# Other places for routing, probability copies and the ninth gated unit in a pipelined transformer layer

## The diff under test

ScalarE takes the copies of probabilities 1, 2, 6 and 7 and makes them before the slot's exponentials; VectorE makes copy 5 at the start of slot 7. The maximum of the router's logits moves to the end of slot 6, before the gated unit, and softmax and selection move from slot 8 to slot 7. VectorE's `stat2` moves ahead of the gated unit of slot 6, and the last part of quantisation behind the addition of V's bias. High part 0 is made by ScalarE right behind the router's exponentials; high and low part 8 move from slot 4 to slot 3. One small copy becomes a maximum of a tile with itself.

```diff
+ACT_COPIES = (1, 2, 6, 7)
...
-                        if 1 <= n <= UNITS and not (t == 8 and e is not None):
+                        if 1 <= n <= UNITS and n - 1 != 8 and not (t == 8 and e is not None):
                             low_part(g, n - 1)
...
                         rstd(f, mean3, GS, mv3, ve3, rs3, var3, rstd3, 1, slice(0, GS))
+                    if c is not None and t == 3:
+                        low_part(c, 8)
                     if p is not None and t == 3:
                         residual(p, odd)
...
                                            bias=lmax[:, s:s + 1], accum_out=esum[:, s:s + 1]).then_inc(r_exp, 1)
+                        high_part(f, 0)
...
+                    if a is not None and t - 2 in ACT_COPIES:
+                        keep_pT(act.copy, act, a, t - 2)
                     if a is not None and t < STEPS:
                         exps(a, t)
-                    if a is not None and t in (8, 9):
-                        keep_pT(act.copy, act, a, t - 2)
...
+                    if c is not None and t == 3:
+                        high_part(c, 8)
...
-                        if 1 <= n <= UNITS:
+                        if 1 <= n <= UNITS and n - 1 not in (0, 8,):
                             high_part(g, n - 1)
...
-                dve.tensor_copy(top[:, :, TOP_K:8], strike[:]).then_inc(route, 1)
+                dve.tensor_tensor(top[:, :, TOP_K:8], strike[:], strike[:], ALU.max).then_inc(route, 1)
...
+                    if a is not None and t == 7:
+                        keep_pT(dve.tensor_copy, dve, a, 5)
                     if f is not None and t == 7:
-                        dve.wait_ge(l_done, at(f, 1, 1))
-                        dve.tensor_reduce(lmax[:], ...).then_inc(l_max, 1)
+                        route_softmax(f)
                     if a is not None and t < STEPS:
                         max_of(a, t)
...
-                    if a is not None and 2 <= t < 8:
+                    if a is not None and 2 <= t < 2 + STEPS and t != 7 and t - 2 not in ACT_COPIES:
                         keep_pT(dve.tensor_copy, dve, a, t - 2)
...
-                    if f is not None and t == 8:
-                        route_softmax(f)
+                    if f is not None and t == 7:
                         route_choose(f)
-                    if has_next(e) and t == 11:
-                        quantise(e + 1, 2)
...
+                    if has_next(e) and t == 11:
+                        quantise(e + 1, 2)
+                    if e is not None and t == 6:
+                        stat2(e)
+                    if f is not None and t == 6:
+                        dve.wait_ge(l_done, at(f, 1, 1))
+                        dve.tensor_reduce(lmax[:], ...).then_inc(l_max, 1)
                     for g, n in ffn_steps(t, f, c):
                         if n < UNITS:
                             gated(g, n)
...
-                    if e is not None and t == 6:
-                        stat2(e)
```

More of the change, by code:

```diff
@@ L779, in step @@
                 for t in range(SLOTS):
+                    if a is not None and t == 7:
+                        keep_pT(dve.tensor_copy, dve, a, 5)
                     if f is not None and t == 7:
-                        dve.wait_ge(l_done, at(f, 1, 1))
-                        dve.tensor_reduce(lmax[:], b_m[:, GT:2 * GT].rearrange("p (s n) -> p s n", s=GS)[:, :, 0:E],
-                                          AX.X, ALU.max, negate=True).then_inc(l_max, 1)
+                        route_softmax(f)
                     if a is not None and t < STEPS:
@@ L847, in step @@
                                           bv_s[:].unsqueeze(1).broadcast_to([P, GS, D]), ALU.add).then_inc(v_ready, 1)
+                    if has_next(e) and t == 11:
[4 more added lines that the diff above has]
+                        dve.wait_ge(l_done, at(f, 1, 1))
+                        dve.tensor_reduce(lmax[:], b_m[:, GT:2 * GT].rearrange("p (s n) -> p s n", s=GS)[:, :, 0:E],
+                                          AX.X, ALU.max, negate=True).then_inc(l_max, 1)
                     for g, n in ffn_steps(t, f, c):
```

## The program it belongs to

```python
h = tok(x)                                   # dequantised rows + positions, LayerNorm
h = h + attn(_layernorm(h))                  # softmax(q k^T / 4, causal) + 1e-9, times v, Wo
scores = softmax(x @ router_w)               # x is _layernorm(h)
topk_w, topk_idx = top_k(scores, 6)
y = sum over picked experts of topk_w * ((silu(x @ w_gate) * (x @ w_up)) @ w_down)
y = y + (silu(x @ ws_gate) * (x @ ws_up)) @ ws_down
h = h + y
```

## Where the time went without the edit

| what | value |
|---|---|
| time, median of three | 3347.35 us (3345.62 to 3350.45) |
| the profiled execution: time, span | 3344.09 us, 3342.3 us |
| TensorE busy | 2767.3 us (83%) |
| VectorE busy | 2394.1 us (72%) |
| ScalarE busy | 1863.0 us (56%) |
| GpSimd busy | 1604.7 us (48%) |
| chain that ended last | TensorE 28%, VectorE 24%, issue 15%, ScalarE 15%, GpSimd 10% |

### One profiled run, no edit

The page is one execution under the profiler, slowest core; times in us unless marked ns, Lnnn a source line. Parts: engine busy times, 40 slices in busy tenths (PEclk is TensorE's granted clock), DMA queues, the critical chain, the costliest instruction groups (busy, mean ns, idle before and its releaser), DMA issues.

```text
span 3342.3 us, 72590 instructions
## 1 busy us (share of the span) xinstructions
PE 2767.3 (83%) x24834; PEld 2520.2 (75%) x24834; DVE 2394.1 (72%) x5565; ACT 1863.0 (56%) x7110; POOL 1604.7 (48%) x2326
## 2 busy tenths in 40 slices
PE   0006999899989998999899989998999898889998
PEld 0005888888888888888888888888888888888887
DVE  8986776777677767776777677767776776677764
ACT  1005666566656665666566656665666565666664
POOL 3014555555555555555555555555555554555443
PEclk9998999999999999999999999999999999999999
DMA  8745233323332333233323332333233323332330
GB/s 304 241 152 105 55 77 63 75 57 74 66 72 58 74 67 71 60 72 67 71 60 71 67 71 59 73 67 71 60 72 67 71 61 69 63 74 58 74 58 11
DMA packets 217165, 263.70 MB, mean 79 GB/s; under 512 B 16480, under 2 KB 205152, under 8 KB 216800
## 3 DMA queue, kind: packets, MB, share of 16 engines
q1 hardware_dynamic: 200864, 236.07, 32.8%
q0 software_dynamic: 6144, 16.79, 1.8%
q10 hardware_dynamic: 9792, 6.24, 0.7%
HBM read 175.14 MB, written 83.89 MB: 78 GB/s over the span
## 4 chain that ended last, share of the span: by engine, by line
PE 28%; DVE 24%; issue 15%; ACT 15%; POOL 10%; DMA 1%; POOLq 0%; SPq 0%; DVEq 0%; ACTq 0%
ACT early L516 7%; DVE late L738 4%; DVE nm L703 4%; PE b_g L900 4%; DVE late L690 3%; PE b_g L902 3%; PE b_g L901 3%; POOL late L368 3%; POOL late L419 3%; ACT late L534 3%; PE b_y L900 2%; PE b_ct L955 2%; ACT hh_hi L529 2%; DVE late L754 2%; PE b_m L991 2%
## 5 line engine op out<-in xcount | busy, mean ns | idle before, releaser
L516 ACT ACTIVATE early<-b_s,nm 128x128 f32<-128x128 f32 x2048 | 723.6, 365 | 355.5 <-DVE nm L703 351.1
L423 POOL TENSOR_TENSOR hh_lo<-late,hh_hi 128x256 fp32r<-128x256 f32 x640 | 478.1, 747 | 628.3 <-ACT hh_hi L529 628.1
L738 DVE SCALAR_TENSOR_TENSOR late<-late,b_g 128x256 f32<-128x256 f32 x640 | 267.8, 418 | 701.0 <-ACT late L534 700.9
L900 PE MATMUL b_g<-z2T_hi,gu_w_hi 128*128 128x256 f32 x2560 | 767.1, 300 | 0.0
L901 PE MATMUL b_g<-z2T_lo,gu_w_hi 128*128 128x256 f32 x2560 | 721.0, 282 | 0.0
L902 PE MATMUL b_g<-z2T_hi,gu_w_lo 128*128 128x256 f32 x2560 | 720.0, 281 | 0.0
L419 POOL TENSOR_TENSOR late<-late 128x256 f32<-128x256 f32 x512 | 381.9, 746 | 517.1 <-DVE late L754 297.8
L900 PEld LDWEIGHTS b_g<-z2T_hi,gu_w_hi 128*128 128x128 f32 x2560 | 482.8, 189 | 26.4 <-issue 24.8
L901 PEld LDWEIGHTS b_g<-z2T_lo,gu_w_hi 128*128 128x128 f32 x2560 | 483.8, 189 | 0.0
L902 PEld LDWEIGHTS b_g<-z2T_hi,gu_w_lo 128*128 128x128 f32 x2560 | 482.5, 188 | 0.0
L937 PE MATMUL b_pt<-ident_f,early 128*128 128x128 f32 x2048 | 312.9, 275 | 126.5 <-DVE late L282 75.6
(11 more groups left out here) (163 smaller groups left out, 6695.3 us busy)
## 6 DMA issues: line engine op xcount, KB each, us to landing
early<-in_table SPq DMA_DIRECT2D x58, 866.5 KB, 4.4
k_st<-k_rows SPq DMA_DIRECT2D x384, 128.0 KB, 4.8
q_st<-q_rows SPq DMA_DIRECT2D x192, 256.0 KB, 7.6
k_rows<-early SPq DMA_DIRECT2D x64, 512.0 KB, 2.9
q_rows<-qT SPq DMA_DIRECT2D x64, 512.0 KB
out<-late SPq DMA_DIRECT2D x64, 256.0 KB, 2.5
late<-in_table,gi POOLq DMA_INDIRECT x128, 3.0
late<-in_down ACTq DMA_DIRECT2D x1, 1024.0 KB, 12.9
```

Source lines behind the costliest of these rows:

```text
L423: pool.tensor_tensor(hh[1][:, u % HBUF, :], hw[:, u % 2, :], hh[0][:, u % HBUF, :].bitcast(F32), ALU.subtract).then_inc(h_lo, 1)
L516: act.activation(pr[:, q % PRS, j, :], b_s[q % 2][:, SEQ * j:SEQ * j + SEQ], ACT.Exp, bias=nm[:, q, j:j + 1], accum_out=sm[:, s, hd:hd + 1 ...
L738: dve.scalar_tensor_tensor(ga[:, u % 2, :], tn[:, u % 2, :], 1.0, b_g[u % 2][:, 0:GT], ALU.add, ALU.mult).then_inc(a_done, 1)
L900: pe.matmul(dst, lhs[0], rhs[0], start=start, stop=False, **kw)
```

## Timing with the edit

The kernel now needs 5.9% less time.

| kernel | median | range | ratio to before, 95% interval |
|---|---|---|---|
| before | 3347.39 us | 3345.62 to 3350.45 | |
| after | 3148.57 us | 3147.91 to 3150.30 | 0.9406 [0.939, 0.9422] |

The account below looks back on a forecast made before the run. No engine is full throughout; a chain of waits from TensorE to VectorE, ScalarE and GpSimd bounds the kernel. 1.3 + 0.6 = 1.9 us per step, 122 us over 64 steps, cut to about 67 us: 3280 us, range 3210 to 3350.

Parts of the forecast that it names:

- routing is the clearest hand-over: TensorE's transpose of the routing weights: weights about 2 us earlier, removing a 1.3 us wait per step.
- the later place of the second gated unit and of the eighth exponentials: Both come later, behind selection and behind a copy and the softmax; each has a slot of slack until TensorE needs them.
- V's addition: V's bias addition no longer behind the last part of quantisation: the 0.6 us wait of z's transposes can go.
- GpSimd's root bounds the first stretch: Slots 2 to 4: chain runs through GpSimd to the normalisation; moved copies and ninth unit's parts do not shorten it.
- The prediction's way to a slower kernel: ScalarE, waiting for transposes before exponential blocks four and five, delays the score chain 0.5 us per step: about 3380 us; slower 0.16.
- the copy wait: TensorE's 1.2 us wait for a VectorE copy of probabilities may shrink as two copies move to ScalarE; little counted.
- that half would be taken back: Of 122 us, somewhat over half, about 67 us, expected; the GpSimd stretch and later eighth exponentials take some back.

## Looking back

### Why the prediction was right in its direction and too high in its time

**The main cause.** The kernel took 3347.4 us before and 3148.6 after, 3.2 us less in each pipeline step of 47.7 us. VectorE's queue in slots 6 to 8 set when TensorE got two things: copy 5 of the probabilities (copies count from 0), for which it waited 1.2 us, and the routing weights, for which it waited 1.3 us. The change puts statistics and the logits' maximum into time in which VectorE stood waiting for a tanh (3.15 us before), so the copy and the selection both come earlier: the weights are ready 32.7 us into the step in place of 35.9, and TensorE waits for neither. Moving the routing alone gave 3264.8 us, 82 of the 199 us, so it is not the whole. All the rest without the routing gave 3352.3 us, no gain, but that is not the worth of the rest: TensorE's clock fell behind the wait for the weights in 10 of the 12 steps read, at some 1.4 us each, and the two steps without a fall were 1.1 us shorter than before. With the routing moved too, the rest gives the other 116 us, 1.9 us per step.

**Right: routing is the clearest hand-over.** The prediction expected the 1.3 us wait for the weights to go because they would come about 2 us earlier. They came 3.1 us earlier, and the wait went (1.48 us of TensorE's time); moved alone, the routing gave the 1.3 us per step that the prediction put on it (82 us over some 63 steps). The prediction took the later place of the second gated unit and of the eighth exponentials for covered by slack; TensorE stood idle before the gated units' first matmuls for 4.3 us in the whole span, under 0.1 us per step.

**Right: V's addition.** The prediction gave 0.6 us per step to putting it ahead of quantisation. TensorE's stretch before z (the transposes in slot 12) became 0.46 us shorter, and with quantisation first again the kernel took 3183.7 us, 35 us more, which is some 0.55 us per step.

**Right: GpSimd's root bounds the first stretch.** The prediction held that the moved copies and the ninth gated unit would shorten nothing in slots 2 to 4, where the chain runs through GpSimd's reciprocal root to the normalised rows. These rows come 20.5 us into the step before and 20.7 after. With the first two copies back on VectorE and the ninth unit's parts back in slot 4 the kernel took 3151.4 us: together, these two parts of the change are worth nothing. That run can't tell whether one gains what the other loses, but TensorE only exchanged a wait before transpose 2 for one of about the same size before the normalised rows (0.6 against 0.8 us). The prediction's way to a slower kernel, ScalarE held up in slots 3 and 4 by copies that wait for transposes, would have cost 0.5 us per step; this run shows no such loss. The 0.15 us by which the first stretch grew goes with the place of quantisation: with quantisation first again the rows came at 20.5 us.

**Wrong: the copy wait.** The prediction said "I count little of it", because it took the 1.2 us wait for a VectorE copy to lie in slots 2 to 4, where the chain runs through GpSimd. It lay in slot 8, before transpose 6: the copy named there is copy 5, which stood behind the gated unit, the statistics and two maxima. The waits for a copy in slots 4 and 6 were others, of 0.5 and 0.2 us. The term that the prediction left out of its sum was worth 1.36 us per step, nearly as much as the routing, and what took it away was VectorE's order and not the copies moved to ScalarE (1 and 2; it made 6 and 7 before, too): with those two back on VectorE the kernel took 3151.4 us, the time of the change. The statistics' place counts most in it: behind the gated unit again, they cost 39 us (3187.2 us); the copy's place behind the score maximum costs 23 us (3171.3 us).

**Wrong: that half would be taken back.** The prediction cut its sum to "somewhat over half". It kept 67 of 122 us, because the GpSimd stretch and the later exponentials of the eighth score block were to take some back. With the missed term the sum is 1.3 + 0.6 + 1.2 = 3.1 us per step, and 3.2 was measured. The stretch up to the normalised rows gave back only 0.15 us, and behind the later exponentials no loss is seen (the stretch from transpose 6 to transpose 7 is 3.37 us before and 3.33 after).

**What hides the worth of each part.** Two waits in series behind one queue are not two independent terms. With copy 5 early and the weights late, TensorE reached transpose 6 some 1.2 us earlier, but its wait for the weights grew from 1.3 to 2.2 us, and it was past them only 0.35 us earlier than before. Undoing the parts one at a time costs 204 us (routing), 39 (statistics), 35 (quantisation), 23 (copy 5) and 3 (copies 1 and 2 with the ninth unit), 303 together, more than the 199 that there are; an estimated 70 of the 204 are the clock's.

**Not settled.** The weights came 1.1 us earlier than the 2 us that the prediction gave them. No run separates the shorter queue from the effect that GpSimd has on the selection's small operations (below). By the rows of one step that effect is small: the two searches for the largest values, the small copy and the cast became 0.08, 0.36 and 0.18 us shorter, and the multiplication ahead of them 0.41 longer, an estimated 0.2 us in all. The new place of the first unit's high part and the maximum in place of the small copy were undone in no run.

### What to carry to other kernels

Find for every wait of the bounding engine the slot where it stands and the instruction instance that releases it, before any of it is set aside; one source line can be eight copies with eight different queues in front of them. Where two waits of one engine stand in series and hang on the same queue, move the last of them first, since an earlier one saves little while the later one stands (here 0.35 of 1.2 us). Short work that isn't urgent belongs in the idle time ahead of a late input, not behind it.

### What the runs showed of the hardware

**A longer wait also took the clock.** With the routing put back, TensorE stood 2.2 us before the weights; about 0.6 us after it went on its granted clock fell to 0.50, the 1.2 GHz level, and came back to full about 3 us later; 10 of 12 steps had it, at some 1.4 us each. In the other two the same wait, 2.15 and 2.19 us, left the clock at 1.00, so the length of the wait alone does not decide it, and what does is not shown. Before the change, behind a wait of 1.3 us at the same place, the granted clock stayed at 1.00 in the windows read. The mean granted clock of the runs says the same: 0.995 before, 0.993 after, 0.968 with the routing put back. The steps without a fall are 2.1 us longer than after the change, an estimated 134 us over 63 steps; the other 70 us of the 204 that this run lost are the clock's. The Trainium skill, on the page "TensorE: Matmul & The Clock Gate", section "What's actually happening", says that the throttled state is the default and that activity releases it; the trace agrees in that the clock fell behind the longest wait of the step and rose under dense work.

**Some small VectorE operations end with GpSimd's.** A copy of four elements per partition took 0.52 us before and the maximum in its place 0.16 us after. The new instruction is not the reason: with the routing put back, that same maximum took 0.51 us, and with the routing moved alone, the old copy took 0.17. What differs is GpSimd. Before, VectorE:

```profile
1611.35 0.52 DVE L720 COPY top<-strike 128x4 f32<-128x4 f32 x1
...
1612.66 0.35 DVE L729 CAST wparts<-wts 128x16 bf16<-128x16 f32 x1
```

and GpSimd in the same time:

```profile
1611.12 0.74 POOL L423 TENSOR_TENSOR hh_lo<-late,hh_hi 128x256 fp32r<-128x256 f32 x1 [0.90 <-ACT hh_hi L529]
1611.84 1.14 POOL L391 TENSOR_SCALAR late<-late,mn,rs 128x256 f32<-128x256 f32 x2
```

The copy ends at 1611.87, GpSimd's first operation at 1611.86; the cast ends at 1613.01, GpSimd's second at 1612.98. After the change GpSimd is idle in that stretch, and the same two take 0.16 and 0.17 us. There it is the multiplication ahead of the selection that meets GpSimd: it takes 0.59 us in place of 0.18 and ends at 1613.42, GpSimd's operation at 1613.38:

```profile
1612.83 0.59 DVE L716 TENSOR_TENSOR p<-ex,erec 128x16 f32<-128x16 f32 x1
```

```profile
1612.65 0.73 POOL L424 TENSOR_TENSOR hh_lo<-late,hh_hi 128x256 fp32r<-128x256 f32 x1 [0.49 <-ACT hh_hi L532]
```

The Trainium skill says on the page "SBUF — State Buffer", section "SBUF: two separate sides", that VectorE and GpSimd share one pair of ports under an exclusive lock: a VectorE operation that runs in a two-port mode or has two inputs in SBUF, and a GpSimd operation, hold it for the whole instruction, and the other waits. The trace agrees for these operations. Operations that read PSUM were not seen to be held: the copies out of PSUM took 0.68 us beside GpSimd and without it.
